# A two-layer graph block in float32: the first block's chunk products placed between the dense quads, and the halves of six blocks added by GpSimd

### What does this kernel compute?

```
def layer0(x, adj, W, b):              # N = 4096, 256 features
    A = (adj != 0).astype(float32)
    hidden = x @ W + b                 # "dense"
    deg = sum(A, axis=0)
    return A @ hidden / deg[:, None]

x = layernorm(x + layer0(x, adj, W0, b0))
# layer1: mx = x @ W1, rows scaled by artanh/tanh of their norms to X, gamma;
#         nom = adj @ (gamma * X), den = adj @ (gamma - 1), midpoint, relu of its log map
x = layernorm(x + layer1(x, adj, W1))
```

### What does the change do?

TensorE does two dense quads, and from then on one chunk of block 0 behind each further quad. The dense tiles rotate over banks 4 to 7 alone, since block 0 now accumulates in banks 0 to 3 meanwhile. VectorE and ScalarE mark and convert in the matching order. The first x load brings two tiles and not one, x is laid out by tile in DRAM, and chunk 3 is loaded behind quad 5 of x and not behind quad 7. In blocks 0 to 5 ScalarE evicts both halves of a bank (512 columns) into one of two SBUF buffers, and GpSimd adds them; blocks 6 and 7 keep the way of before.

```diff
--- before.py
+++ after.py
@@ -16,6 +16,7 @@
 RING = 3
 HIDS = 8
 BANKS = 8
+POOLED = 6
 KT = F // P
 G = F + 4
 FW = 2 * F + 4
@@ -81,7 +82,7 @@
             "mx_square", "mx_norm", "scale", "gamma1", "den", "den_size", "inv_size", "alpha_size", "positive",
             "sign", "reduced", "gap", "both", "pull", "pulled", "reach", "factor", "variance", "rstd", "warm")}
 
-        xT = wide[:, 0:T * F].rearrange("p (q k i) -> p q k i", q=Q, k=KT)
+        xT = wide[:, 0:T * F].rearrange("p (q c k i) -> p q c k i", q=Q, c=C, k=KT)
         x_again = wide[:, 0:T * F].rearrange("p (t f) -> p t f", t=T)
         mx = x_again
         sums = wide[:, :].rearrange("p (t g) -> p t g", t=T)
@@ -111,6 +112,7 @@
         tile_done = sem("tile_done")
         hi_stored = sem("hi_stored")
         sum_ready = sem("sum_ready")
+        added = sem("added")
         x1_ready = sem("x1_ready")
         x1_transposed = sem("x1_transposed")
         x1T_stored = sem("x1T_stored")
@@ -142,7 +144,7 @@
         @block.sync
         def _(sp):
             def load_xT(q):
-                sp.dma_start(xT[:, q, :, :], x_cols[q]).then_inc(xT_landed[q], 16)
+                sp.dma_start(xT[:, q, :, :, :], x_cols[q]).then_inc(xT_landed[q], 16)
 
             def load_chunk(n):
                 if RAW <= n < CHUNKS + RAW:
@@ -152,17 +154,20 @@
                 sp.dma_start(raw[:, n % RAW, :, :], adj_cols[(n % CHUNKS) // Q, n % Q])\
                     .then_inc(raw_landed[n % RAW], 16)
 
-            sp.dma_start(xT[:, 0, :, 0:P], x_cols[0, :, :, 0:P]).then_inc(first_landed, 16)
-            sp.dma_start(xT[:, 0, :, P:W], x_cols[0, :, :, P:W]).then_inc(xT_landed[0], 16)
+            sp.dma_start(xT[:, 0, 0:2, :, :], x_cols[0, :, 0:2, :, :]).then_inc(first_landed, 16)
+            sp.dma_start(xT[:, 0, 2:C, :, :], x_cols[0, :, 2:C, :, :]).then_inc(xT_landed[0], 16)
             load_xT(1)
             load_chunk(0)
             load_xT(2)
             load_chunk(1)
             load_xT(3)
             load_chunk(2)
-            for q in range(4, Q):
-                load_xT(q)
-            for n in range(RAW, CHUNKS):
+            load_xT(4)
+            load_xT(5)
+            load_chunk(3)
+            load_xT(6)
+            load_xT(7)
+            for n in range(RAW + 1, CHUNKS):
                 load_chunk(n)
                 if n >= 24 and n % 6 == 0 and n < 48:
                     g = (n - 24) // 6
@@ -201,6 +206,11 @@
                 pool.wait_ge(hi_done, t + 1)
                 pool.tensor_tensor(feats[:, t, F:2 * F], hid[:, t % HIDS, :], feats[:, t, 0:F].bitcast(F32),
                                    ALU.subtract).then_inc(split_done, 1)
+
+            for t in range(C * POOLED):
+                pool.wait_ge(hi_stored, t + 1)
+                pool.tensor_tensor(nodes[:, t, :], x1T[t % 2][:, 0:F], x1T[t % 2][:, F:2 * F], ALU.add)\
+                    .then_inc(added, 1)
 
             class Asked:
                 made = 0
@@ -291,10 +301,17 @@
                 for c in range(C):
                     t = C * b + c
                     wait_tile(b, c)
-                    act.activation(nodes[:, t, :], acc[:, c, 0:F], ACT.Copy).then_inc(hi_stored, 1)
+                    if b < POOLED:
+                        if t > 1:
+                            act.wait_ge(added, t - 1)
+                        act.activation(x1T[t % 2], acc[:, c, :], ACT.Copy).then_inc(hi_stored, 1)
+                    else:
+                        act.activation(nodes[:, t, :], acc[:, c, 0:F], ACT.Copy).then_inc(hi_stored, 1)
 
             def store_x1T(u):
                 act.wait_ge(x1_transposed, u + 1)
+                if u == 0:
+                    act.wait_ge(added, C * POOLED)
                 if u > 1:
                     act.wait_ge(mx_done, u - 1)
                 act.activation(x1T[u % 2], p_rows[:, u % 2, :], ACT.Copy).then_inc(x1T_stored, 1)
@@ -335,13 +352,18 @@
                 .then_inc(bias_landed, 16)
             act.wait_ge(const_ready, 3)
             warm(ACT.Copy)
-            for q in range(Q):
+            for t in range(6):
+                high_part(t)
+            convert(0)
+            for t in range(6, 12):
+                high_part(t)
+            convert(1)
+            for q in range(3, Q):
                 for t in range(C * q, C * (q + 1)):
                     high_part(t)
-                if q < RING:
-                    convert(q)
-
-            for n in range(RING, CHUNKS - 6):
+                convert(q - 1)
+
+            for n in range(Q - 1, CHUNKS - 6):
                 convert(n)
                 if n % Q == 1 and n > Q:
                     store_high(n // Q - 1)
@@ -398,12 +420,12 @@
                 q, c = divmod(t, C)
                 if t == 0:
                     pe.wait_ge(first_landed, 16)
-                elif t == 1 or c == 0:
+                elif t == 2 or c == 0 and q > 0:
                     pe.wait_ge(xT_landed[q], 16)
-                if t >= BANKS:
-                    pe.wait_ge(hid_ready, t - BANKS + 1)
+                if t >= C:
+                    pe.wait_ge(hid_ready, t - C + 1)
                 for k in range(KT):
-                    last = pe.matmul(banks[:, t % BANKS, 0:F], xT[:, q, k, c * P:(c + 1) * P], w0_sb[:, k, :],
+                    last = pe.matmul(banks[:, C + t % C, 0:F], xT[:, q, c, k, :], w0_sb[:, k, :],
                                      start=(k == 0), stop=(k == KT - 1))
                 last.then_inc(dense_done, 1)
 
@@ -413,11 +435,10 @@
                 if b == 0:
                     pe.wait_ge(split_done, C * (q + 1))
                 for i in range(C):
-                    if q == 0:
-                        if b == 0:
-                            pe.wait_ge(hid_ready, T - BANKS + i + 1)
-                        else:
-                            pe.wait_ge(sum_ready, C * (b - 1) + i + 1)
+                    if q == 0 and 0 < b <= POOLED:
+                        pe.wait_ge(hi_stored, C * (b - 1) + i + 1)
+                    if q == 0 and b > POOLED:
+                        pe.wait_ge(sum_ready, C * (b - 1 - POOLED) + i + 1)
                     for c in range(C):
                         last = pe.matmul(acc[:, i, :], ring[:, n % RING, c, i * P:(i + 1) * P],
                                          feats[:, C * q + c, 0:2 * F],
@@ -437,7 +458,7 @@
                 for i in range(C):
                     if q == 0:
                         if b == 0:
-                            pe.wait_ge(sum_ready, C * (Q - 1) + i + 1)
+                            pe.wait_ge(sum_ready, C * (Q - 1 - POOLED) + i + 1)
                         else:
                             pe.wait_ge(sums_stored, C * (b - 1) + i + 1)
                     for c in range(C):
@@ -489,10 +510,14 @@
             for _ in range(6):
                 pe.matmul(banks[:, BANKS - 1, 0:P], ident[:, :], ident[:, :], start=True, stop=True)
             pe.wait_ge(w0_landed, 16)
-            for t in range(T):
+            for t in range(2 * C):
                 hidden(t)
             pe.wait_ge(const_ready, 3)
-            for n in range(CHUNKS - Q):
+            for q in range(2, Q):
+                for t in range(C * q, C * (q + 1)):
+                    hidden(t)
+                chunk0(q - 2, nothing)
+            for n in range(Q - 2, CHUNKS - Q):
                 chunk0(n, nothing)
             pe.wait_ge(w1_landed, 16)
             for q in range(Q - 1):
@@ -528,7 +553,7 @@
                 dve.wait_ge(dense_done, t + 1)
                 if t >= HIDS:
                     dve.wait_ge(split_done, t - HIDS + 1)
-                dve.tensor_tensor(hid[:, t % HIDS, :], banks[:, t % BANKS, 0:F], bias_sb[:, :], ALU.add)\
+                dve.tensor_tensor(hid[:, t % HIDS, :], banks[:, C + t % C, 0:F], bias_sb[:, :], ALU.add)\
                     .then_inc(hid_ready, 1)
 
             def mark(n):
@@ -569,7 +594,10 @@
 
             def residuals(q):
                 dve.wait_ge(x_landed[q // 2], 16)
-                dve.wait_ge(sum_ready, C * (q + 1))
+                if q < POOLED:
+                    dve.wait_ge(added, C * (q + 1))
+                else:
+                    dve.wait_ge(sum_ready, C * (q + 1 - POOLED))
                 for t in range(C * q, C * (q + 1)):
                     last = residual0(t)
                 link(last)
@@ -671,15 +699,19 @@
                 last.then_inc(feats_ready, 1)
 
             dve.wait_ge(bias_landed, 16)
-            for q in range(Q):
+            for t in range(6):
+                hidden(t)
+            mark(0)
+            for t in range(6, 12):
+                hidden(t)
+            mark(1)
+            mark(2)
+            for q in range(3, Q):
                 for t in range(C * q, C * (q + 1)):
                     hidden(t)
-                if q < 6:
-                    mark(q)
-            for n in range(6, CHUNKS):
+                mark(q)
+            for n in range(Q, CHUNKS):
                 mark(n)
```

(4 more changed lines are left out.)

### What does the profiler show before the change?

How to read it: one execution, slowest core, us unless ns; L and a number is a source line. 1 busy time by engine, 2 the same in 40 slices (tenths; PEclk the granted TensorE clock), 3 DMA queues, 4 the chain that set the end, 5 groups by cost and what they waited for, 6 DMA issues and landing times.

```text
span 575.6 us, 9228 instructions
## 1 busy us (share of the span) xinstructions
PE 550.7 (96%) x3404; PEld 495.8 (86%) x3404; DVE 349.9 (61%) x1328; ACT 342.9 (60%) x399; POOL 100.6 (17%) x105
## 2 busy tenths in 40 slices
PE   8889999999999999999999999999999999999980
PEld 7778888888888888888879999999999999999980
DVE  3698885957694949899778741056205530456436
ACT  2545656555555555587777675586557755685822
POOL 2570000000000000022497530031003100111102
PEclk9989999999999999999999999999999999999995
DMA  8969897878987696800004479769777777778740
GB/s 311 418 248 399 332 364 294 347 311 323 382 323 305 256 327 248 338 2 0 1 13 179 177 257 333 287 221 310 281 287 284 265 268 287 280 258 275 276 186 37
DMA packets 23101, 148.06 MB, mean 257 GB/s; under 512 B 2448, under 2 KB 3728, under 8 KB 6672
## 3 DMA queue, kind: packets, MB, share of 16 engines
q1 hardware_dynamic: 22640, 147.07, 67.9%
q10 hardware_dynamic: 416, 0.39, 0.3%
HBM read 143.26 MB, written 4.19 MB: 256 GB/s over the span
## 4 chain that ended last, share of the span: by engine, by line
PE 78%; DVE 11%; DMA 4%; POOL 2%; issue 2%; ACT 2%; SPq 0%; DVEq 0%; ACTq 0%; POOLq 0%
PE banks L422 37%; PE banks L446 19%; PE banks L448 19%; DMA raw<-in_adj_cols_dram 4%; DVE nodes L566 2%; DVE stats L559 2%; DVE nodes L587 2%; PE banks L406 2%; POOL feats L225 1%; PE banks L472 1%; POOL mx_norm L211 1%; DVE marks L540 1%; DVE moments L562 1%; ACT L260 0%; DVE nodes L549 0%
## 5 line engine op out<-in xcount | busy, mean ns | idle before, releaser
L446 PE MATMUL banks<-feats,ring 128*128 128x260 f32 x1024 | 245.2, 284 | 0.9 <-ACT ring L282 0.9
L422 PE MATMUL banks<-feats,ring 128*128 128x512 f32 x1024 | 245.9, 398 | 0.0
L448 PE MATMUL banks<-feats,ring 128*128 128x256 f32 x1024 | 244.5, 281 | 0.0
L422 PEld LDWEIGHTS banks<-feats,ring 128*128 128x128 f32 x1024 | 191.5, 188 | 43.0
L446 PEld LDWEIGHTS banks<-feats,ring 128*128 128x128 f32 x1024 | 192.9, 188 | 1.2 <-ACT ring L282 1.1
L448 PEld LDWEIGHTS banks<-feats,ring 128*128 128x128 f32 x1024 | 193.0, 189 | 0.1
L282 ACT ACTIVATE ring<-marks 128x2048 fp32r<-128x2048 uint8 x64 | 122.5, 1914 | 90.7 <-PE banks L422 85.1
L540 DVE TENSOR_SCALAR_CACHE_REDUCE marks<-raw 128x512 uint8<-128x512 f32 x256 | 158.6, 681 | 20.9 <-DMA raw<-in_adj_cols_dram 20.7
L282 ACT ACTIVATE ring<-raw 128x2048 fp32r<-128x2048 f32 x64 | 121.7, 1913 | 67.8 <-PE banks L448 66.7
L732 DVE SCALAR_TENSOR_TENSOR x1T_sb<-wide 128x256 f32<-128x256 f32 x32 | 13.5, 423 | 104.2 <-ACT wide L325 104.0
L211 POOL TENSOR_TENSOR roots<-spread,exponents 128x8 f32<-128x8 f32 x8 | 13.1, 1643 | 228.5 <-DVEq L519 228.5
(11 more groups left out here) (112 smaller groups left out, 326.1 us busy)
## 6 DMA issues: line engine op xcount, KB each, us to landing
raw<-in_adj_cols_dram SPq DMA_DIRECT2D x128, 1024.0 KB, 5.2
wide<-in_x_dram SPq DMA_DIRECT2D x4, 1024.0 KB, 7.6
wide<-in_x_cols_dram SPq DMA_DIRECT2D x7, 512.0 KB, 14.1
out_dram<-nodes SPq DMA_DIRECT2D x7, 512.0 KB, 8.9
wide<-in_x_cols_dram SPq DMA_DIRECT2D x1, 384.0 KB, 5.6
out_dram<-nodes SPq DMA_DIRECT2D x1, 384.0 KB, 2.3
w_sb<-in_w_dram ACTq DMA_DIRECT2D x1, 256.0 KB, 2.9
w_sb<-in_w_dram SPq DMA_DIRECT2D x1, 256.0 KB, 6.1
```

Source lines behind the costliest of these rows:

```text
L422: last = pe.matmul(acc[:, i, :], ring[:, n % RING, c, i * P:(i + 1) * P], feats[:, C * q + c, 0:2 * F], start=(q == 0 and c == 0), stop=(q ...
L446: pe.matmul(acc[:, i, 0:G], columns, feats[:, t, F:FW], start=(t == 0), stop=False)
L448: last = pe.matmul(acc[:, i, 0:F], columns, feats[:, t, 0:F], start=False, stop=(t == T - 1))
```

### How fast was the old version?

| | |
|---|---|
| median of 3 runs | 575.95 us (575.08 to 577.15) |
| the profiled execution | 577.36 us, span 575.6 us |
| TensorE matmul busy | 550.7 us, 96% of the span |
| VectorE, ScalarE, GpSimd busy | 349.9, 342.9, 100.6 us |
| mean granted TensorE clock | 0.986 |
| HBM read, written | 143.26 MB, 4.19 MB |

### What happened to the run time?

New time over old: 0.9933, so faster.

The changed kernel took 571.94 us (median of 4 runs, 571.9 to 572.2) beside 575.52 us (574.88 to 577.15) of the kernel before on the same chip: ratio 0.9933, 95% interval 0.9915 to 0.9952, so 3.6 us or 0.7% faster (2.8 to 4.9 us by the interval). The forecast was 571.0 us.

What follows compares the result with a forecast made beforehand. TensorE was taken to bound the kernel, with only its losses at head, middle and tail to be won. 2.98 + 1.66 + 0.6 - 0.3 = 4.9 us off 575.95 gave 571.0 us, range 569.4 to 573.6.

Steps and rivals of the forecast that it cites:

- The stall behind chunk 3: Head, dense tiles: TensorE's 2.98 us stand for VectorE's bias adds, held up by chunk 3's landing, goes away.
- half clock: 32 dense matmuls behind that stall, at granted clock 0.83: 7.0 us instead of 8.66 us, 1.66 us more won.
- The first load: Start of head: two tiles in the first load let tile 1 run earlier; 0.6 of 0.96 us idle won.
- A new wait of 0.3 us: Chunk 0's product, due near 16 us with its ring buffer filled at about 15.5 us: at most 0.3 us lost.
- It fits, and is worth nothing: Eviction moved off VectorE, which is not waited for: ScalarE and GpSimd keep pace with a tile every 0.9 us; no gain.
- The way to the other side: Chunk marks between bias adds, four banks' cover: late landings stall TensorE and lower its clock; 577.8 us, slower given 0.05.

### Why was the prediction right in its number and only in part in its account?

**Main cause.** The changed kernel is 3.6 us faster (575.5 to 571.9 us, and 4.1 us, from 576.2 to 572.1 us, when measured again) because TensorE now works through the first 70 us without a stall and at a granted clock of 1.00. Three parts of the change make that: VectorE's wait for chunk 3 no longer reaches TensorE, the first quad of x lands about 2 us sooner from its new layout (4.0 us after its issue, against 5.6 to 6.6 us), and the adds of the evicted halves have left VectorE's queue. The third earns nothing alone (576.5 us) and decides the rest: with the new head but the adds left on VectorE the kernel took 587.0 us, 10.7 us more than before, and with only marks 3 to 5 moved back the adds on VectorE made it 581.6 us, on GpSimd 575.1 us.

**The stall behind chunk 3: mechanism right, size half right.** The prediction took 2.98 us of stall and 1.66 us of half clock off, from one trace. In that traced execution its terms nearly close: with the whole 0.96 us of early idle, less 0.18 us by which the first matmuls start later, they are 5.4 us, and the first transposes started 5.45 us sooner. But that execution took 577.36 us, and the sum was taken off a median of 575.95 us, 1.4 us lower. Another trace of the same kernel had neither stall nor half clock behind one; there the second load of x came 0.9 us later and TensorE ran at about half rate until about 14 us, which cost nearly the same (first transposes at 246.44 us instead of 247.23 us). An early loss and the stall can stand in for each other: a TensorE that was late already did not fill its banks before chunk 3 had landed. With the stall taken away safely (marks 3 to 5 moved back, adds on GpSimd) and x as it was, the gain was only 1.1 us by the medians (576.18 to 575.06 us) and 1.5 us by the ratio.

**The first load: credited to the wrong edit and too small.** The prediction gave 0.6 us to having two tiles in the first load. With one tile there and all else changed the kernel took 571.75 us, the same. That leaves the layout of x by tile. Put on top of moved marks and GpSimd's adds (with the first load of two tiles), it took the kernel from 575.06 to 572.63 us, 2.4 us across two sessions in which the kernel before stood at 576.2 us both times. The load of the rest of the first quad landed about 4.0 us after its issue instead of 5.6 to 6.6 us, so the idle of 0.96 to 2.25 us went, and with it the half rate that followed it in two of five traces. The term was too small by about a factor of four: it was priced from one execution's 0.96 us, without the slow matmuls that can follow. The 2.4 us hold with the stall behind chunk 3 already gone. The layout alone on the kernel before wasn't run; there TensorE would still have to wait for chunk 3, which landed at 27.23 us, so it may be worth less. Whether it is the longer runs or the somewhat shorter issue of the loads (0.37 to 0.42 us each, against 0.59 to 0.67 us) wasn't separated. The Trainium skill, in "DMA: Bandwidth & Descriptors", Specifications, gives 512 B as the least transfer for line rate; the loads here were in runs of 512 and 1536 B before, at or above it, and still landed later than runs of 1 to 3 KB.

**A new wait of 0.3 us: none came.** TensorE went from its third dense quad to chunk 0 at 15.84 us without one.

**"It fits, and is worth nothing", of the eviction: the step that failed.** It fits: ScalarE copied a whole bank in 0.59 us on average, less than the 0.76 us counted, and GpSimd added in 0.74 us. The prediction asked whether VectorE was waited for in the old schedule; it wasn't, and the eviction part alone was indeed worth nothing (576.50 against 576.29 us). It did not ask when VectorE comes to those adds in the new schedule, in which TensorE is 5 us earlier. They stand behind the marks of chunk 15. In the kernel before VectorE was there at 66.42 us, 0.72 us before the first add could start. With chunk products between the quads, block 0 ends near 63 us, while chunk 15 is marked only at 76.2 us, since the loads had paused while the marks kept the pace of the dense quads (DMA engines 0.30 busy in 45 to 55 us, where the kernel before shows 1.01) and then could not catch up at 0.95 and more. TensorE stood 13.8 us for adds that take 0.4 us each. The larger part of that is VectorE's, which came to them 9.8 us later than before, and the smaller is TensorE's, which wanted them about 5 us sooner. That their place and not their work is the cause is shown by leaving them on VectorE and moving block 0's behind chunk 10 and block 1's behind chunk 21: 577.0 us instead of 587.0 us, with two stalls of 0.7 and 2.9 us left. The Trainium skill says in "PSUM — Partial Sum Buffer", Engine vs sequencer instructions, that VectorE's queue is strict FIFO; the trace agrees, the adds were ready from 63.46 us on and ran at 76.23 us.

**The chunk products between the quads are worth about 0.5 us.** With moved marks, GpSimd's adds and the new layout, but all dense quads first and chunk 3 loaded behind them, the kernel took 572.63 us beside 572.12 us, and its first transposes started 0.62 us later. The part that gives the change its name was the smallest.

**The way to the other side** was put at marks between bias adds with four banks for cover. It did not occur. The real one was at the first block's end, 63 us into the kernel, and worth 10.7 us and not the 1.9 us forecast.

That the sum came out near was in part luck. It gave 4.6 us to the stall and its clock, where taking them away first won 1.1 to 1.5 us, and 0.6 us to the first load, where the layout then won 2.4 us. How the gain splits in another order wasn't run. And the eviction, put at nothing, was in the change: without it the same sum would have been forecast, and the time would have been 587 us.

### What carries over to other kernels?

When a change lets the bounding engine run earlier, go to the next place where it meets each other engine and read there how early that engine was: here 0.72 us ahead of an add was all the room that a 5 us advance had, and the new order made the other engine 9.8 us later as well, since its loads had paused. Work on an in-order engine is late by what stands before it in program order, above all by instructions that wait for a DMA, so short work that frees a buffer is put ahead of those or on another queue. A stall read from one trace is to be looked for in a second one before it is taken off the time.

### What was not expected of the hardware?

- Two traces of the same kernel lost their time at different places: 2.98 us of stall at 27 us with a granted clock of 0.74 and 0.84 in 28 to 36 us in one, 1.89 us of idle at 6 us with about half the rate up to some 14 us in the other, for first transposes 0.8 us apart. Idle time at 6 us was not always followed by slow matmuls: a third trace with 1.84 us there, in a kernel that differs only in its later marks, shows 9, 11 and 11 records in the 2 us stretches from 8 us on, where the slow one shows 5, 6 and 6. The kernel without either loss also had the narrower times, 571.9 to 572.3 us over 8 runs, where the kernel before spread over 574.7 to 579.9 us.
- The clock stayed low after the work resumed: behind the 13.76 us stall the stretch 74 to 78 us shows 0.50 and 78 to 82 us 0.59, with TensorE busy all of the latter at 12 matmul records against 19.
- A load of 384 KB in 256 runs of 1536 B took 5.6 to 6.6 us to land in five traces, the same bytes in 128 runs of 3 KB 4.0 us in one, at the start of the kernel where several loads are in flight.
